# The columns of the normalised input: transposed on TensorE, or loaded from a second layout and normalised on VectorE

### Which function is being tuned?

```python
x = L0_attn_hidden_states                    # (4, 1024, 512)
xn = _layernorm(x, axis=-1)                  # (x - mean) / sqrt(var + 1e-5)
s = _L0_attn_ref(xn, ...)                    # gated delta rule: projections w_qkvz, w_ba, conv, recurrence, w_out
g = _silu(_L0_ffn_ref(xn, ...))              # the part below
x = x + s * g

def _L0_ffn_ref(x, ...):
    routed = sigmoid(x @ w_router + b_router) > 0.5
    h1 = rmsnorm(x, norm1_w)
    h = x + (h1 @ wv + bv) @ wo              # "attention merge": wv and wo are merged into one matrix
    h2 = rmsnorm(h, norm2_w)
    mlp = (silu(h2 @ w_gate) * (h2 @ w_up)) @ w_down     # 512 -> 1408 -> 512
    return where(routed, h + mlp, x)
```

### What does the change do?

The host gives the input a second time, transposed (`x_cols`, 512 x 4096). From unit 1 on, SyncE loads the unit's 512 x 256 piece of it straight into `xt`. The means and scales, which lie one per partition, are stored to a small scratch tensor in DRAM by four transfers of 128 single values and loaded back as two lines of 256 values on every partition (in a buffer of zeros that is no longer needed). VectorE subtracts the line of means from `xt` and multiplies it by the line of scales, one operation each over 128x1024, at the new step `xhat` ahead of the places where the transposes stood. For those units the transposes and ScalarE's copies are gone; rows are still normalised for the router and the sums. Some semaphores are merged, with counts changed to match (left out below).

```diff
+        lines = zero[:].rearrange("p (a t) -> p a t", a=2)
...
         def pool_variance(pool, u):
             pool.wait_ge(s["mvs"], NJ * (u + 1))
             if u:
                 pool.wait_ge(s["xnd"], NJ * u)
+            if u >= 2:
+                pool.wait_ge(s["st_out"], 32 * NJ * (u - 1))
             pool.tensor_scalar(rstd[:], mv[:, :, 1], LN_EPS, None, ALU.add).then_inc(s["rst"], 1)
-            pool.wait_ge(s["rst"], 2 * u + 1)
+            pool.wait_ge(s["rst"], 4 * u + 1)
             pool.tensor_tensor(rstd[:], rstd[:], mhalf[:], ALU.pow).then_inc(s["rst"], 1)
...
                 dve.bn_stats(stats[:, j, :], xn[:, u % 2, j, :]).then_inc(s["stat"], 1)
+            if u >= 2:
+                dve.wait_ge(s["st_out"], 32 * NJ * (u - 1))
             if u:
                 dve.wait_ge(s["xnd"], NJ * u)
-                dve.wait_ge(s["rst"], 2 * u - 1)
+                dve.wait_ge(s["rst"], 4 * u - 3)
...
                 pe.wait_ge(s["xtd"], n)
-            if u and j == 0:
-                pe.wait_ge(s["gc_exp"], u)
...
         def act_columns(act, u, j):
-            if u >= 2 and j == 0:
-                act.wait_ge(s["a_ps"], NJ * (u - 1))
-                act.wait_ge(s["xt_out"], 16 * (u - 1))
             act.wait_ge(s["trx"], NJ * u + j + 1)
             act.activation(xt[:, u % 2, :, j * P:(j + 1) * P], bank[0][:].rearrange("p (k c) -> p k c", k=KT), ACT.Copy).then_inc(s["xtd"], 1)
 
+        def dve_columns(dve, u):
+
+            dve.wait_ge(s["xt_in"], 16 * u)
+            dve.wait_ge(s["st_in"], 16 * u)
+            raw = xt[:, u % 2]
+            mean, scale = (lines[:, i].unsqueeze(1).broadcast_to([P, KT, FTILE]) for i in range(2))
+            dve.tensor_tensor(raw, raw, mean, ALU.subtract).then_inc(s["xtd"], 1)
+            dve.wait_ge(s["xtd"], NJ * u + 1)
+            dve.tensor_tensor(raw, raw, scale, ALU.mult).then_inc(s["xtd"], 1)
+
         def pe_attn(pe, u, j):
 
             n = NJ * u + j
-            pe.wait_ge(s["xtd"], n + 1)
+            pe.wait_ge(s["xtd"], NJ * (u + 1) if u else j + 1)
...
-            dve.wait_ge(s["trx"], n + 1)
+            if u == 0:
+                dve.wait_ge(s["trx"], n + 1)
...
             if u == 0:
                 pe.wait_ge(s["r_in"], R_IN)
+            else:
+                pe.wait_ge(s["gc_exp"], u)
...
-        front = ["gate", "gate", ("cum",), "gate", ("rates",), ("columns", 0), "gate", ("columns", 1), "gate", ("attn", 0), "gate", ("scale", 0), ("ba",), ("attn", 1), "gate",
+        front = ["gate", "gate", ("cum",), "gate", ("rates",), ("xhat",), ("columns", 0), "gate", ("columns", 1), "gate", ("attn", 0), "gate", ("scale", 0), ("ba",), ("attn", 1), "gate",
                  ("scale", 1), ("soft", 0), "gate", ("back", 0), "gate", ("back", 1), ("tokens",), "gate", "gate"]
         first = ["gate", "gate", "gate", ("combine", 2), ("others", 2), ("stats",), ("normalise",), ("soft", 1), "gate", ("router",), "gate", ("soft", 2), "gate", ("soft", 3), "gate",
-                 ("cum",), ("columns", 0), "gate", ("rates",), ("columns", 1), ("attn", 0), "gate", ("scale", 0), ("ba",), ("attn", 1), "gate", ("scale", 1), ("soft", 0), "gate",
+                 ("cum",), ("xhat",), ("columns", 0), "gate", ("rates",), ("columns", 1), ("attn", 0), "gate", ("scale", 0), ("ba",), ("attn", 1), "gate", ("scale", 1), ("soft", 0), "gate",
                  ("back", 0), ("back", 1), ("tokens",)]
         assert front.count("gate") == FT and first.count("gate") == FT
         sums = {("columns", 1): [("combine", 0)], ("scale", 0): [("others", 0)], ("tokens",): [("combine", 1), ("others", 1)]}
-        order = [((kind, *i), 0) for kind, *i in [("stats",), ("normalise",), ("router",)] + [part for step in front if step != "gate" and step[0] not in ("cum", "rates") for part in [step, *sums.get(step, ())]]]
+        order = [((kind, *i), 0) for kind, *i in [("stats",), ("normalise",), ("router",)] + [part for step in front if step != "gate" and step[0] not in ("cum", "rates", "xhat") for part in [step, *sums.get(step, ())]]]
...
+                def columns_in(u):
+                    if u >= 2:
+                        sp.wait_ge(s["a_ps"], NJ * (u - 1))
+                        sp.wait_ge(s["ba_ps"], u - 1)
+                        sp.wait_ge(s["xt_out"], 16 * (u - 1))
+                    sp.dma_start(xt[:, u % 2], x_cols[:, u * FTILE:(u + 1) * FTILE].rearrange("(k p) t -> p k t", p=P)).then_inc(s["xt_in"], 16)
+
+                def lines_through(u):
+                    sp.wait_ge(s["mvs"], NJ * (u + 1))
+                    sp.wait_ge(s["rst"], 4 * u + 2)
+                    if u == 1:
+                        sp.wait_ge(s["z_out"], 16 * len(zeros))
+                    else:
+                        sp.wait_ge(s["st_in"], 16 * (u - 1))
+                        sp.wait_ge(s["xtd"], NJ * u)
+                    for j in range(NJ):
+                        for i, part_of in enumerate((mv[:, j, 0:1], rstd[:, j:j + 1])):
+                            sp.dma_start(stat_d[i, j * P:(j + 1) * P].rearrange("(p a) -> p a", a=1), part_of).then_inc(s["st_out"], 16)
+                    sp.wait_ge(s["st_out"], 32 * NJ * u)
+                    sp.dma_start(lines, stat_d.rearrange("a t -> (a t)").partition_broadcast(P).rearrange("p (a t) -> p a t", a=2)).then_inc(s["st_in"], 16)
...
+                columns_in(1)
+                lines_through(1)
                 for u in range(1, UNITS_F + 1):
                     if u < UNITS_F:
                         columns_out(u)
                     if u + 1 < UNITS_F:
                         sp.wait_ge(s["hk"], 2 * NJ * u)
                         load(u + 1)
+                        columns_in(u + 1)
...
+                    if u + 1 < UNITS_F:
+                        lines_through(u + 1)
                     for j in range(NJ):
                         sp.wait_ge(s["g_done"], NJ * (u - 1) + j + 1)
...
+                    elif kind == "xhat":
+                        dve_columns(dve, u)
...
-                    if kind == "columns":
+                    if kind == "columns" and u == 0:
                         act_columns(act, u, *i)
...
-                    if kind == "columns":
+                    if kind == "columns" and u == 0:
                         pe_columns(pe, u, *i)
...
+    stat_d = nc.dram_tensor("stat_scratch", (2, FTILE), F32, kind="Internal").ap()
...
-    give("x", np.asarray(inputs["L0_attn_hidden_states"]).reshape(BATCH * T, D))
+    rows = np.asarray(inputs["L0_attn_hidden_states"]).reshape(BATCH * T, D)
+    give("x", rows)
+    give("x_cols", rows.T)
```

More of the change, by code:

```diff
@@ L147, in load_columns, with feed_forward @@
     sp.dma_start(r["xtile"][:, q % 2], xt_d[:, :, b * PADT + i * TILE:b * PADT + i * TILE + WIN]).then_inc(r[f"x_in{q % 2}"], 16)
-def feed_forward(nc, bank, r, x, cst, masks, w_qkvz, w_ba, conv_w, dt_bias, a_log, norm_weight,
+def feed_forward(nc, bank, r, x, x_cols, stat_d, cst, masks, w_qkvz, w_ba, conv_w, dt_bias, a_log, norm_weight,
                  w_router, b_router, norm1_w, wvt, bv, wo, norm2_w, w_gate, w_up, w_down, xt_d, g_d, gate_d, row_d):
@@ L199, in feed_forward @@
         N_SOFT, SOFT_STEPS = SERIES + 11, (3, 5, SERIES - 2, 5)
-        names = ["c_in", "r_in", *(f"w_in{e}" for e in range(KT)), "g_in0", "g_in1", "g_in2", "d_in", "set", "z_out", "bvb", "wvo_ps", "wvo_sb", "cb_ps", "cb_sb",
-                 "x_in0", "x_in1", "stat", "mvs", "rst", "xnd", "sqd", "scr", "r1", "kpt", "xc",
+        lines = zero[:].rearrange("p (a t) -> p a t", a=2)
+        names = ["c_in", "r_in", *(f"w_in{e}" for e in range(KT)), "g_in0", "g_in1", "g_in2", "d_in", "set", "z_out", "wvo_ps", "wvo_sb", "cb_ps", "at_sum",
+                 "x_in0", "x_in1", "stat", "mvs", "rst", "xnd", "scr", "kpt", "xc",
                  "trx", "xtd", "xt_out", "a_ps", "h_sb", "sq_sb", "r2", "h2s", "trh", "h2td", "hk",
                  "comb", "tok", "ga_ps", "gb_ps", "p1_sb", "sum_sb", "out_sb", "g_act", "hid_sb", "d_ps", "selw", "g_done",
-                 "nega", "ba_ps", "soft", "soft_exp", "gc_ps", "gc_exp", "gset", "gt_out0", "gt_out1"]
+                 "nega", "ba_ps", "xt_in", "st_out", "st_in", "soft", "soft_exp", "gc_ps", "gc_exp", "gset", "gt_out0", "gt_out1"]
         s = {n: sem("f_" + n) for n in names}
@@ L225, in pe_merge_weights @@
                         i.then_inc(s["wvo_ps"], 1)
-            pe.wait_ge(s["bvb"], 1)
+            pe.wait_ge(s["at_sum"], 1)
             for e in range(KT):
@@ L238, in dve_spread_bias @@
             dve.wait_ge(s["c_in"], 16 * len(small))
-            dve.tensor_copy(bvb[:], bv_sb[:].unsqueeze(2).broadcast_to([P, KT, P])).then_inc(s["bvb"], 1)
+            dve.tensor_copy(bvb[:], bv_sb[:].unsqueeze(2).broadcast_to([P, KT, P])).then_inc(s["at_sum"], 1)
         def dve_bias(dve):
             dve.wait_ge(s["cb_ps"], 1)
-            dve.tensor_copy(cbias[:], bank[6][:]).then_inc(s["cb_sb"], 1)
+            dve.tensor_copy(cbias[:], bank[6][:]).then_inc(s["at_sum"], 1)
```

(40 more changed lines are left out.)

### What does the profiler show before the change?

One profiled execution on the slowest core, in us unless ns is written; L12 is line 12 of the kernel. 1 busy time (PEld: TensorE's weight loads), 2 busy tenths in 40 slices (PEclk: granted clock), 3 DMA queues, 4 the chain that ended last, 5 costly groups with the idle time before them and its releaser, 6 DMA issues. The chain is left out here.

```text
span 4085.9 us, 83454 instructions
## 1 busy us (share of the span) xinstructions
PE 4018.7 (98%) x29372; PEld 3018.0 (74%) x29372; DVE 3040.6 (74%) x6476; ACT 2298.7 (56%) x5934; POOL 1455.9 (36%) x1744
## 2 busy tenths in 40 slices
PE   7999999999999999999999999999999999999998
PEld 5777787877767777777777777777777777777775
DVE  5555545555478888778888887888888888887885
ACT  1222222222267766766667666666666666676664
POOL 2222222222124333333433333334444444444445
PEclk8999999999999999999999999999999999999999
DMA  4001010000344344434333445454444445444434
GB/s 142 28 28 33 20 31 22 28 28 17 127 115 105 100 104 115 104 101 109 97 100 101 107 121 140 110 143 113 122 112 122 110 119 130 121 126 129 117 106 100
DMA packets 794817, 389.04 MB, mean 95 GB/s; under 512 B 466464, under 2 KB 721952, under 8 KB 794400
## 3 DMA queue, kind: packets, MB, share of 16 engines
q1 hardware_dynamic: 758304, 328.47, 30.4%
q10 hardware_dynamic: 36096, 55.24, 4.8%
HBM read 230.91 MB, written 152.60 MB: 94 GB/s over the span
## 5 line engine op out<-in xcount | busy, mean ns | idle before, releaser
L1094 PE MATMUL bank<-xtile,wt 128*128 128x259 f32 x4096 | 1070.1, 390 | 6.3 <-PEq L659 2.5
L1094 PEld LDWEIGHTS bank<-xtile,wt 128*128 128x128 f32 x4096 | 735.0, 190 | 148.4 <-issue 59.4
L1486 ACT ACTIVATE xyinv<-bank 128x512 f16<-128x512 f32 x768 | 451.6, 589 | 317.7 <-PE bank L1429 313.9
L1743 PE MATMUL bank<-wot,xnt 128*128 128x512 f32 x1024 | 537.5, 611 | 1.3 <-DVE xnt L1702 0.8
L1098 PE MATMUL bank<-wt,xtile 128*128 128x512 f32 x1024 | 520.3, 606 | 0.0
L1462 DVE TENSOR_TENSOR wlev<-bank,mask 128x256 f16<-128x256 f32 x768 | 317.1, 414 | 149.7 <-PE bank L1429 146.0
L446 PE MATMUL bank<-hb,wt 128*128 128x128 f32 x2816 | 375.5, 277 | 8.4 <-DVE part L486 5.7
L1124 DVE SCALAR_TENSOR_TENSOR vraw<-bank,taps,vraw 128x256 f32<-128x256 f32 x768 | 363.5, 476 | 26.7 <-ACT vraw L1117 13.1
L446 PEld LDWEIGHTS bank<-hb,wt 128*128 128x128 f32 x2816 | 349.5, 193 | 30.5 <-issue 21.5
L1429 PEld LDWEIGHTS bank<-xyinv,lth 128*128 128x128 f16 x3584 | 202.1, 98 | 143.2 <-issue 70.8
L523 PE MATMUL bank<-wd_sb,hid 128*128 128x512 f32 x704 | 304.8, 592 | 0.0
(11 more groups left out here) (189 smaller groups left out, 8484.6 us busy)
## 6 DMA issues: line engine op xcount, KB each, us to landing
v_scratch<-vraw SPq DMA_DIRECT2D x64, 512.0 KB, 3.2
vtok<-v_scratch SPq DMA_DIRECT2D x512, 64.0 KB, 2.1
x_scratch<-tq SPq DMA_DIRECT2D x508, 64.0 KB, 1.8
xnt<-x_scratch SPq DMA_DIRECT2D x508, 64.0 KB, 2.4
grows<-row_scratch ACTq DMA_DIRECT2D x126, 256.0 KB, 3.7
k_scratch<-kraw SPq DMA_DIRECT2D x32, 512.0 KB, 2.6
ktok<-k_scratch SPq DMA_DIRECT2D x256, 64.0 KB, 2.4
b_scratch<-kraw SPq DMA_DIRECT2D x256, 64.0 KB, 1.8
```

Source lines behind the costliest of these rows:

```text
L1094: j = pe.matmul(b_p[:, 0:WIN], wt[:, k, c:c + P], xtile[:, par, k, :], **st)
L1486: act.activation(dst, b_inv[p][:].rearrange("p (a h b s) -> p a h b s", a=2, h=HEADS, s=z), ACT.Copy).then_inc(s[f"xy_sb{p}"], 1)
L1743: i = pe.matmul(b_o[:], xnt[:, h], wot[:, h], start=(h == 0), stop=(h == GV - 1))
```

### What were the times without the change?

| | |
|---|---|
| time, median of 3 runs | 4095.62 us (4094.95 to 4097.18) |
| the profiled execution's own time | 4087.71 us |
| span of the profile | 4085.9 us, mean granted TensorE clock 0.995 |
| TensorE matmuls busy | 4018.7 us (98%) |
| VectorE busy | 3040.6 us (74%) |
| ScalarE busy | 2298.7 us (56%) |
| GpSimd busy | 1455.9 us (36%) |

### Did it help?

Run time stayed within half a per cent, down by 0.38%.

The kernel after takes 4077.44 us (median of 6 runs, 4075.25 to 4083.12) where the kernel before takes 4096.24 (6 runs). The ratio is 0.9962, with a 95% interval of 0.9952 to 0.9972: faster by 0.28% to 0.48%. On the median of 4095.62 us that the prediction started from, 0.9962 is 15.6 us less, with an interval of 11.5 to 19.7 us. The two medians themselves differ by more, 18.8 us. The execution of the kernel before whose profile is read here took 4087.71 us, 8.5 us less than the median of the six, while the profiled one of the kernel after (4077.98) lies near its median; so their spans are not compared as wholes, but stage by stage.

The account below looks back on a forecast made before the run. TensorE was taken to bound the feed-forward stage outright, busy without a gap; 4095.6 - 13.2 for dropped transposes + 0.6 for the first such unit gives 4083 us, between 4078 and 4091, with chances of 0.84 faster, 0.1 the same, 0.06 slower.

Parts of the forecast that it names:

- ScalarE's copies: Feed-forward units: ScalarE's evictions go too, but leave an engine with idle time and give nothing.
- eight transposes per unit: TensorE's queue, feed-forward stage: two fours at 0.44 us, 0.88 us a unit, dropped in 15 of 16 units: 13.2 us gained.
- the first unit of the new kind: First unit with loaded columns: 0.6 us added, since the start-up's combinations also load VectorE there.
- The passes on VectorE: Each changed unit: two passes of 1.36 us, 2.7 together, ending near 462.3, with about 2.3 us left before the attention merge.
- strongest counter-case: Lines or passes late in every unit: TensorE stands 1.5 us at the merge in each of 15, near 4105 us; slower: 0.06.
- The lines: DMA path: scale ready at 441.5, stores and broadcast 5.5 us each, lines landing near 452.5, 7 us ahead of VectorE's use.
- the store of the finished rows: SyncE's later stores in each unit: put back a few us, their buffers asked for a unit later.
- The later stages should only shift: Stages after the feed-forward part: they should only shift, with no term of their own in the sum.

### Why was the prediction right in direction and 3 to 4 us short in size?

The prediction was 4083 us, 12.6 us faster than before, with a range of 4078 to 4091. The measured ratio of 0.9962 puts the time at 4080 us on the same base (the median of its own runs, 4077.4, is just under the range). The ratio's interval, a gain of 11.5 to 19.7 us, holds the 12.6 us too. That the forecast was short is read from the feed-forward stage, the only one whose code changed: it became 16.4 us shorter.

**The main cause: TensorE has fewer instructions in a stage that it bounds.** The prediction took eight transposes per unit at 0.44 us for four, 0.88 us a unit. Between the down projections of units 13 and 14 the kernel before takes 64.59 us and the kernel after 63.73: 0.87 us. With the transposes put back into the kernel after, into a free bank and unread by anyone, a unit took 64.60 us again, and the time was 4089.0 us, 0.9996 of the kernel before (4089.9 in that comparison; 0.9987 to 1.0006). So what is gained in the settled units is the time of the transposes in TensorE's queue, 14 x 0.87 = 12.2 us, and not ScalarE's copies, which stayed left out in that run. With unit 1's own eight that is 13.1 of the stage's 16.4 us; the other 3.3 us are the next paragraph's. The right price was the distance from the first transpose to the next matmul, 0.11 us each; the mean of one in the rows is 273 ns, since matmuls overlap, and would have given 2.5 times the gain.

**The step that failed: the first unit of the new kind.** The prediction charged 0.6 us for it beyond the transposes, on the ground that VectorE is loaded at the start. The stage gained 4.18 us there, of which the ordinary 0.88 were forecast: the term was +0.6 where the measured one is -3.3. The trace of the kernel before shows what was left out of the sum, at 79.13 us: TensorE stood 2.74 us ahead of the transposes, because they share PSUM bank 0 with the decay sums, which ScalarE had not yet read; in its queue that is 2.90 us. The first four transposes then took 0.88 us in place of 0.44, the mean granted clock being 0.57 of full speed from 76 to 80 us, most of it at the lower of its two levels, 1.2 GHz in place of 2.4. With the transposes kept and only moved to another bank the stage became 2.6 us shorter (1085.1 against 1087.7 us), so the wait was really removed and not moved on; counted from a mark just ahead of unit 1's front, which that execution reached 0.7 us later, it is 3.3 us. The wait and the slow four make up the whole -3.3 us. The change had moved the wait to the small product for the gates, two gate steps later, where it costs nothing. The term counted VectorE's load in that stretch and none of TensorE's waits there. The 0.6 us themselves were not found: in unit 1 the two passes end at 79.54 us and the merge starts at 81.00 without a wait.

**The passes on VectorE fit, by the margin that was forecast, but not as computed.** The forecast was 1.36 us each, with 2.3 us left before the merge. Measured were 1.22 and 1.63 us, and 2.3 us left (453.81 to 456.10); that the margin is the same to a tenth is partly luck, since one pass was taken too long and the other too short. The 1.36 us came from an operation with one input in PSUM (0.68 us for 128x512), which is not the case of these passes. Without passes and lines the settled unit took the same 63.73 us. The second pass is longer than the first, and GpSimd's operations beside them are stretched: the product of the hidden values 1.27 us in place of 0.73, the addition of the bias 2.25 in place of 1.27. In the timeline the long operation of one engine ends 0.6 to 1.1 us after the other engine's operation that began before it, each time by a little less than what it takes alone. The Trainium skill states a mechanism for this in "SBUF — State Buffer", section "Who interferes with whom": VectorE and GpSimd share a port pair, which a VectorE operation with two inputs in SBUF and a GpSimd operation that reads SBUF take for their whole length, and the other waits. The trace agrees: the 1.22 us pass became 1.63 and the 1.27 us addition 2.25 where they met. With four passes the third took 2.18 us, TensorE stood 1.08 us at the merge in every settled unit, and the time was 1.0022 of the kernel before (4101.1 against 4089.9 us), which on 4095.62 is 4104.6 us. The prediction's strongest counter-case (the passes come late, 4105 us) was therefore a real edge, with 2.3 us between.

**The lines came later than forecast, with 3.9 us left where 7 were claimed.** The prediction let four stores of means and scales pass in 5.5 us and the broadcast of the two lines in another 5.5. The scale is ready at 432.92, the four stores are issued by 434.75, the broadcast at 442.37, its data land near 447.1, and VectorE starts at 450.93. The 5.5 us were those of a transfer of 256 KB; each of the stores took 7 to 8 us for half a KB, and from the first store to the issue of the broadcast it is 9.4 us. SyncE stands at them for 7.6 us, and the store of the finished rows behind them is issued at 442.74; its buffer is asked for a unit later, and without lines and passes a settled unit was no shorter, so that costs nothing. In unit 1 the stores took 8.5 and 9.8 us, and the data landed near 75.6, 1.0 us ahead of the first pass.

**"The later stages should only shift" holds within their own scatter.** From its first product to the end of the span, the recurrent stage took between 2998.2 and 3004.9 us in seven profiles, with and without the second input; the profiles of before and after happened to be the two ends of this. The feed-forward stage's gain is 16.4 us (16.0 in a second profile of the kernel after), the ratios give 15.6 (11.5 to 19.7) and, in a second comparison, 16.8 us (11.5 to 22.5). Whether a few microseconds are also gained or lost behind the feed-forward stage stays open: the kernel with the transposes in another bank, 2.6 us ahead at the end of that stage in its profile, was not faster as a whole (1.0009 of the kernel before, 1.0000 to 1.0019).

### What carries over to other kernels?

In a stage where one engine is busy without a gap, price a removed instruction by the distance between starts in its queue, not by its duration, and multiply. Then look apart at the first and last rounds of the change, where the engine still waits: an instruction that goes may take with it a wait on a bank that it shared, which here was worth nearly four units of the steady gain (3.3 us against 0.87). Work moved to a less loaded engine is free only up to its margin before the next use; measure that margin in the timeline (2.3 us here), and count in what the moved work does to an engine with which it contends.

### What did the runs show of the hardware?

- 128x1024 float32 operations of VectorE with both inputs in SBUF took 1.22 us alone, and 1.63 and 2.18 us beside GpSimd's operations, which were stretched from 0.73 to 1.27 and from 1.27 to 2.25 us.
- A store of 128 values of 4 bytes, one from each partition, took 7 to 8 us from issue to landing, four of them in a row; a broadcast of 2 KB to 128 partitions, 256 KB in all, 4.7 us.
- 128x128 float32 transposes lasted 273 ns each, but took 0.11 us each of TensorE's queue at the full clock; four behind a wait of 2.74 us, at a granted clock of 0.57, took 0.88 us of the queue instead of 0.44.
- In unit 1 of the kernel with four passes of VectorE the mean granted clock went from 0.88 (80 to 84 us, with a wait of 1.91 us in it) to 0.57 (84 to 88 us), and the eight matmuls behind the wait took 5.40 us in place of 3.60; behind 1.08 us in each settled unit it stayed full.
